# Three PSUM banks for ScalarE, four in one piece for VectorE, and maxima of two banks in one instruction

**Trace summary.** The page is one execution under the profiler, slowest core; times in us unless marked ns, Lnnn a source line. Parts: engine busy times, 40 slices in busy tenths (PEclk is TensorE's granted clock), DMA queues, the critical chain, the costliest instruction groups (busy, mean ns, idle before and its releaser), DMA issues.

```text
span 1161.3 us, 23849 instructions
## 1 busy us (share of the span) xinstructions
PE 993.8 (86%) x8068; PEld 445.5 (38%) x8068; DVE 902.2 (78%) x3451; ACT 717.2 (62%) x1308; POOL 188.8 (16%) x380
## 2 busy tenths in 40 slices
PE   5989999999989998766667767988899999988896
PEld 3433333333345565533334344443322222223445
DVE  5889898886456777799999996666689999956532
ACT  2166678776777787622333435568458787787772
POOL 3000010001111121133333332111000000011100
PEclk8689999999999999956668787899779999999998
DMA  5745422140223444201100020214221221212100
GB/s 184 222 83 165 130 81 74 55 121 20 64 84 122 143 141 156 84 27 38 56 19 19 1 65 1 86 64 152 86 91 66 82 73 49 65 55 93 47 10 19
DMA packets 83956, 92.69 MB, mean 80 GB/s; under 512 B 5821, under 2 KB 73596, under 8 KB 83708
## 3 DMA queue, kind: packets, MB, share of 16 engines
q1 hardware_dynamic: 83547, 90.64, 25.0%
q10 hardware_dynamic: 288, 0.52, 0.2%
HBM read 55.94 MB, written 38.19 MB: 81 GB/s over the span
## 4 chain that ended last, share of the span: by engine, by line
PE 52%; DVE 35%; issue 5%; ACT 4%; POOL 2%; DMA 1%; SPq 1%; POOLq 0%; DVEq 0%; ACTq 0%
PE o_bank L567 12%; PE d_bank L466 7%; DVE V L1085 6%; DVE TK L1121 4%; DVE TK L1116 4%; PE a_bank L525 4%; PE a_bank L675 3%; PE a_bank L516 3%; DVE V L1106 3%; PE d_bank L697 3%; DVE V8B L1111 3%; DVE XN L1190 3%; ACT P L854 2%; DVE STAT L1177 2%; PE a_bank L653 2%
## 5 line engine op out<-in xcount | busy, mean ns | idle before, releaser
L854 ACT ACTIVATE P<-a_bank 128x512 f32<-128x512 f32 (+1 forms) x832 | 443.9, 598 | 258.7 <-PE a_bank L541 99.1
L466 PE MATMUL d_bank<-KS,QS 64*128 64x512 bf16 x512 | 187.2, 412 | 17.9 <-DVE V L1085 8.9
L1082 DVE CUSTOM_DVE_ANT_0 JUNK<-d_bank,SHARE 128x512 bf16<-128x512 f32 x256 | 165.0, 687 | 20.7 <-PE d_bank L466 16.8
L1085 DVE TENSOR_REDUCE V<-d_bank 128x1 f32<-128x512 f32 x256 | 158.9, 682 | 13.9 <-PE d_bank L466 13.3
L567 PE MATMUL o_bank<-P,VW 128*18 128x512 f32 (+3 forms) x1536 | 155.6, 502 | 0.0
L516 PE MATMUL a_bank<-QS,KS 64*128 64x512 bf16 x512 | 145.6, 390 | 4.0 <-ACT P L854 3.3
L1450 POOL CAST MP<-V 128x16 bf16<-128x16 f32 x112 | 34.6, 309 | 647.0 <-DVE V L1082 207.2
L1091 DVE TENSOR_REDUCE V<-d_bank 128x4 f32<-128x308 f32 x192 | 81.9, 470 | 57.4 <-PE d_bank L475 57.4
L466 PEld LDWEIGHTS d_bank<-KS,QS 64*128 64x128 bf16 x512 | 43.3, 95 | 168.0 <-DVE V L1085 77.0
L475 PE MATMUL d_bank<-KC,QS 64*128 64x77 bf16 x1024 | 57.5, 208 | 56.9 <-DVE TK L1116 50.5
L475 PEld LDWEIGHTS d_bank<-KC,QS 64*128 64x128 bf16 x1024 | 35.4, 100 | 137.5 <-issue 66.6
(11 more groups left out here) (159 smaller groups left out, 1686.2 us busy)
## 6 DMA issues: line engine op xcount, KB each, us to landing
QS<-q_scr SPq DMA_DIRECT2D x112, 256.0 KB, 3.4
q_scr<-PARTS SPq DMA_DIRECT2D x28, 384.0 KB, 2.5
KS<-k_scr SPq DMA_DIRECT2D x32, 256.0 KB, 3.7
q_scr<-PARTS SPq DMA_DIRECT2D x28, 256.0 KB, 3.0
KS<-kw_scr SPq DMA_DIRECT2D x16, 256.0 KB, 4.9
q_scr<-PARTS SPq DMA_DIRECT2D x28, 128.0 KB, 3.3
k_scr<-PARTS SPq DMA_DIRECT2D x8, 384.0 KB, 3.2
W<-in_wts SPq DMA_DIRECT2D x8, 320.0 KB, 4.2
```

Of the source, the lines that this page charges most:

```text
L466: mm = pe.matmul(o[:, :], query_of(n, h)[:, qt * PT:qt * PT + PT], key_of(n, h), start=True, stop=True)
L854: act.activation(P[0:KP, i % 2, h, :], a_bank[t % 4][0:KP, :], ACT_EXP, scale=SCALE).then_inc(a_drained, 1)
L1082: mm = dve.tensor_tensor_reduce(JUNK[:, c % 2, :], ps[:, :], MASKN[:, qt, :], 1.0, LOW, ALU.add, ALU.max, o)
L1085: mm = dve.tensor_reduce(o, ps[:, :], AX.X, ALU.max)
```

**Starting point.**

| what | value |
|---|---|
| median of 3 runs | 1156.95 us (1153.17 to 1163.76) |
| the profiled execution, its own time | 1163.12 us |
| its span in the profile | 1161.3 us |
| TensorE busy | 993.8 us (86%) |
| VectorE busy | 902.2 us (78%) |
| ScalarE busy | 717.2 us (62%) |
| GpSimd busy | 188.8 us (16%) |
| L1085, unmasked self maxima on VectorE | 256 of 682 ns |
| L1082, masked self maxima on VectorE | 256 of 687 ns |
| L1091, cross maxima on VectorE | 192 of 470 ns |
| L854, exponentials on ScalarE | 832 of 598 ns |

**Reference program.**

```python
s = jnp.einsum('bqhd,bkhd->bhqk', q, k) * scale
s = jnp.where(mask, s, jnp.finfo(s.dtype).min)      # block 0 only
a = jax.nn.softmax(s, axis=-1)
o = jnp.einsum('bhqk,bkhd->bqhd', a, v)
...
x = x + gate * (o @ w_out)                          # then layer norm, the next attention or an MLP
```

**Change tried.** The ring of ScalarE goes from four banks to three. The ring of VectorE goes from three banks to four, allocated as one tensor, so that neighbouring banks can be read by one instruction. All waits for a free bank follow the new ring lengths. For unmasked self, window and plain cross attention, two maxima tiles that belong to the same half step and stand in neighbouring banks (not in the last and the first) are reduced by one `tensor_reduce` over both banks, which waits for both to be filled and then counts both as drained. Masked self-attention and the top-16 stage keep one instruction for each tile.

```diff
-        a_bank = [stack.enter_context(nc.psum_tensor(f"a_bank{i}", [PT, 512], f32)) for i in range(4)]
-        d_bank = [stack.enter_context(nc.psum_tensor(f"d_bank{i}", [PT, 512], f32)) for i in range(3)]
+        a_bank = [stack.enter_context(nc.psum_tensor(f"a_bank{i}", [PT, 512], f32)) for i in range(3)]
+        d_banks = stack.enter_context(nc.psum_tensor("d_banks", [PT, 4, 512], f32))
+        d_bank = [d_banks[:, i, :] for i in range(4)]
...
             # m_scores, and every other fill of a d_bank
-                since(pe, d_drained, i - 2)
-                o = d_bank[i % 3]
+                since(pe, d_drained, i - 3)
+                o = d_bank[i % 4]
...
             # t_scores (two banks, i and i + 1)
-                since(pe, a_drained, i - 2)
+                since(pe, a_drained, i - 1)
-                    o = a_bank[(i + 1 - e) % 4][0:KP, :]
+                    o = a_bank[(i + 1 - e) % 3][0:KP, :]
...
             # every other fill of an a_bank
-                since(pe, a_drained, i - 3)
+                since(pe, a_drained, i - 2)
...
+            def two_banks(n, c):
+                return not (att(n).get("topk") or att(n)["kind"] == SELF and att(n).get("mask")
+                            ) and D_OF["m", n, c] % 4 < 3
+
+            def reduce_two(n, c):
+                u, kind = n % 4, att(n)["kind"]
+                if c == 0:
+                    since(dve, max_split, n - 3)
+                i = d_next(("m", n, c))
+                d_next(("m", n, c + 1))
+                dve.wait_ge(d_filled, i + 2)
+                ps = d_banks[:, i % 4:i % 4 + 2, :]
+                if kind == SELF:
+                    qt, h = divmod(c, G)
+                    mm = dve.tensor_reduce(V8[:, u, qt, h:h + 2, 0], ps, AX.X, ALU.max)
+                elif kind == WINDOW:
+                    mm = dve.tensor_reduce(V8[:, u, :, c:c + 2, 0].rearrange("p t c -> p c t"),
+                                           ps.rearrange("p c (t k) -> p c t k", t=NT), AX.X, ALU.max)
+                else:
+                    o = V8[:, u, c // 2 * 2:c // 2 * 2 + 2, :, 0].rearrange("p t (r e) -> p e (t r)", e=E2)
+                    mm = dve.tensor_reduce(o, ps.rearrange("p e (j k) -> p e j k", j=G)[:, :, :, 0:LC], AX.X, ALU.max)
+                mm.then_inc(d_drained, 2)
...
             def slot(n, r, half):
-                for m, c in chunks(n, r, half):
-                    reduce(m, c)
+                wanted = chunks(n, r, half)
+                while wanted:
+                    m, c = wanted.pop(0)
+                    if (m, c + 1) in wanted and two_banks(m, c):
+                        reduce_two(m, c)
+                        wanted.remove((m, c + 1))
+                    else:
+                        reduce(m, c)
```

More of the change, by code:

```diff
@@ L524, in t_scores @@
                             rows = slice(e * HALF64, e * HALF64 + HALF64)
-                            mm = pe.matmul(a_bank[(i + 1 - e) % 4][:, :], ident[rows, :], mask[rows, kt, :],
+                            mm = pe.matmul(a_bank[(i + 1 - e) % 3][:, :], ident[rows, :], mask[rows, kt, :],
                                            start=False, stop=ident is IDX)
@@ L575, in turn_out @@
                 i = d_new(("out", n))
-                since(pe, d_drained, i - 2)
+                since(pe, d_drained, i - 3)
                 for qt in range(NT):
-                    mm = pe.transpose(d_bank[i % 3][:, qt * PT:qt * PT + PT], OTS[:, n // 2 % 2, qt * PT:qt * PT + PT],
+                    mm = pe.transpose(d_bank[i % 4][:, qt * PT:qt * PT + PT], OTS[:, n // 2 % 2, qt * PT:qt * PT + PT],
                                       IDF[:, :])
@@ L603, in turn_on @@
                 pe.wait_ge(d_drained, D_OF["out", ITEMS * PHASES[p - 1]["att"] + G * s + G - 1] + 1)
-                since(pe, a_drained, i - 3)
+                since(pe, a_drained, i - 2)
                 for t in range(NT):
-                    mm = pe.transpose(a_bank[i % 4][:, t * PT:t * PT + PT], ON[:, s, t, :], IDF[:, :])
+                    mm = pe.transpose(a_bank[i % 3][:, t * PT:t * PT + PT], ON[:, s, t, :], IDF[:, :])
                 mm.then_inc(a_filled, 1)
@@ L630, in turn_xn @@
                 i = a_new(("xn", p, s))
-                since(pe, a_drained, i - 3)
+                since(pe, a_drained, i - 2)
                 for t in range(NT):
-                    mm = pe.transpose(a_bank[i % 4][:, t * PT:t * PT + PT], XN[:, LN_NTH[p, s] % 2, t, :], IDF[:, :])
+                    mm = pe.transpose(a_bank[i % 3][:, t * PT:t * PT + PT], XN[:, LN_NTH[p, s] % 2, t, :], IDF[:, :])
                 mm.then_inc(a_filled, 1)
@@ L647, in project @@
                         i = d_new((what, p, s, side))
-                        since(pe, d_drained, i - 2)
-                        pe.matmul(d_bank[i % 3][:, :], w, h_of(p, s), start=True, stop=True).then_inc(d_filled, 1)
+                        since(pe, d_drained, i - 3)
+                        pe.matmul(d_bank[i % 4][:, :], w, h_of(p, s), start=True, stop=True).then_inc(d_filled, 1)
                 else:
                     i = a_new(("side", p, s, side))
-                    since(pe, a_drained, i - 3)
-                    pe.matmul(a_bank[i % 4][:, :], wt(name, side), h_of(p, s), start=True, stop=True
+                    since(pe, a_drained, i - 2)
+                    pe.matmul(a_bank[i % 3][:, :], wt(name, side), h_of(p, s), start=True, stop=True
                               ).then_inc(a_filled, 1)
@@ L658, in project_v @@
                 i = a_new(("v", p, s))
-                since(pe, a_drained, i - 3)
-                o = a_bank[i % 4]
+                since(pe, a_drained, i - 2)
+                o = a_bank[i % 3]
                 if bias:
@@ L673, in up @@
                     i = a_new(("up", p, s, c))
-                    since(pe, a_drained, i - 3)
-                    pe.matmul(a_bank[i % 4][:, :], wt(w1, c), h_of(p, s), start=True, stop=True
+                    since(pe, a_drained, i - 2)
+                    pe.matmul(a_bank[i % 3][:, :], wt(w1, c), h_of(p, s), start=True, stop=True
                               ).then_inc(a_filled, 1)
@@ L678, in up @@
                     i = d_new(("up", p, s, c))
-                    since(pe, d_drained, i - 2)
-                    pe.matmul(d_bank[i % 3][:, :], wt(w1, NT + c), h_of(p, s), start=True, stop=True
+                    since(pe, d_drained, i - 3)
+                    pe.matmul(d_bank[i % 4][:, :], wt(w1, NT + c), h_of(p, s), start=True, stop=True
                               ).then_inc(d_filled, 1)
@@ L702, in turn_context @@
                 i = a_new((what,))
-                since(pe, a_drained, i - 3)
+                since(pe, a_drained, i - 2)
                 for b in range(B):
-                    mm = pe.transpose(a_bank[i % 4][:, b * LC:b * LC + LC], src[:, b, :], IDF[0:LC, 0:LC])
+                    mm = pe.transpose(a_bank[i % 3][:, b * LC:b * LC + LC], src[:, b, :], IDF[0:LC, 0:LC])
                 mm.then_inc(a_filled, 1)
@@ L713, in context_key @@
                 i = a_new(("ctx_k", l))
-                since(pe, a_drained, i - 3)
-                pe.matmul(a_bank[i % 4][:, 0:B * LC], wt(kw, kc), src, start=True, stop=True).then_inc(a_filled, 1)
+                since(pe, a_drained, i - 2)
+                pe.matmul(a_bank[i % 3][:, 0:B * LC], wt(kw, kc), src, start=True, stop=True).then_inc(a_filled, 1)
             def context_value(l):
@@ L748, in setup @@
                     i = a_new(("vec",))
-                    pe.transpose(a_bank[i % 4][:, 0:N_VEC], VROW[0:N_VEC, :], IDF[0:N_VEC, 0:N_VEC]
+                    pe.transpose(a_bank[i % 3][:, 0:N_VEC], VROW[0:N_VEC, :], IDF[0:N_VEC, 0:N_VEC]
                                  ).then_inc(a_filled, 1)
@@ L755, in setup @@
                     i = d_new(("mod0",))
-                    modulation(d_bank[i % 3], range(2)).then_inc(d_filled, 1)
+                    modulation(d_bank[i % 4], range(2)).then_inc(d_filled, 1)
                     keep_busy(10)
@@ L765, in setup @@
                         i = a_new(("mask", kt))
-                        since(pe, a_drained, i - 3)
+                        since(pe, a_drained, i - 2)
                         for qt in range(NT):
-                            mm = pe.transpose(a_bank[i % 4][:, :].bitcast(bf16)[:, qt * PT:qt * PT + PT],
+                            mm = pe.transpose(a_bank[i % 3][:, :].bitcast(bf16)[:, qt * PT:qt * PT + PT],
                                               MASKN[:, qt, kt * PT:kt * PT + PT], IDB[:, :])
@@ L775, in setup @@
                         i = a_new(("gate", n))
-                        since(pe, a_drained, i - 3)
-                        pe.matmul(a_bank[i % 4][:, :], ONES[:, :], DIAG[:, n % 2, :, :].rearrange("p a b -> p (a b)"),
+                        since(pe, a_drained, i - 2)
+                        pe.matmul(a_bank[i % 3][:, :], ONES[:, :], DIAG[:, n % 2, :, :].rearrange("p a b -> p (a b)"),
```

(44 more changed lines are left out.)

6 lines of the change are left out of this document (3 added, 3 removed).

**Effect.** The edit cost 5.7% of the run time.

| kernel | median us | ratio to the kernel before, 95% interval |
|---|---|---|
| before | 1159.57 (4 runs) | |
| changed | 1225.68 (4 runs) | 1.0574 [1.0516, 1.0631] |

The change costs 66 us. It is spread unevenly. The table cuts both traces where ScalarE copies the last output tile of each attention; a row holds an attention and what is woven into it, so norms and MLPs of the block before sit in it too.

The account below looks back on a forecast made before the run. No engine had much room in the unmasked self stage, so hand-overs decide. Unmasked 13 us less about 7 (6), masked 6, cross and window 6: about 18 us longer, predicted 1175 us, range 1150 to 1198.

Parts of the forecast that it names:

- The main cause: ScalarE's ring: with three banks a scores pair waits for the last pair's first exponential, beginning 0.6 us later in unmasked self-attention.
- tens: TensorE's wait for ScalarE, 3.3 us before, should grow to tens of us.
- 0.1 us for each of 64 masked steps: Masked self-attention: six matmuls to a pair and less exposure to ScalarE's shorter ring, so 6 us longer.
- 0.2 us for each of 64 unmasked steps: Unmasked self-attention: 13 us longer from ScalarE's ring; the new wait hides where VectorE held TensorE already.
- 1.5 us for each of four cross and window stages: Cross and window stages outside top-16: 6 us longer in all; VectorE has slack there.
- 7 us for VectorE: Unmasked self-attention: about 7 us comes back from VectorE, leaving 6 us of the 13 us loss.
- VectorE's gain: Unmasked self-attention: two-bank maxima save 0.07 to 0.1 us on each of perhaps 90 pairs, 6 to 9 us of VectorE time.
- The strongest rival way: Both self stages: VectorE sets the pace, 15 us come off, ScalarE's wait hides, 1142 us; faster by over 1% given 0.15.

**Why the prediction got the side and not the size.**

The forecast was slower, 1175 us in a range to 1198; measured were 1225.68 us beside 1159.57 us. Slower was right, and 18 us stand against 66.

**The main cause, rightly named.** The loss comes from ScalarE's ring, one bank shorter. With three banks a pair of score tiles needs at least the first exponential of the pair just before; with four only the last one of the pair before that. The kernel before with this one wait made longer, and nothing else, took 1215.92 us beside 1162.67, 53 us more; with all the waits of a ring of three on ScalarE's side it took 1236.72 us, 74 us more. Exponentials over half their columns, 0.38 us instead of 0.59, cut the distance between changed and old kernel from 66 to 29.5 us. So the loss hangs on the time from a filled bank to its release. TensorE's waits for exponentials in the self stages went from 3.3 to 31.3 us; the forecast said "tens".

**The step that failed: the sizes of the terms.** The forecast took 0.1 us for each of 64 masked steps (6 us), 0.2 us for each of 64 unmasked steps (13 us), 1.5 us for each of four cross and window stages (6 us), nothing for tiles that fill one bank alone, and took off 7 us for VectorE. With only the wait of the pair made longer, the masked stage lost 24 us and the four cross and window stages together 21 us: these two terms were too small by a factor of three to four. The unmasked stage lost 11 us, so that term was about right. Four things were missed:

- The masked stage was called less exposed for its six matmuls to a pair. But ScalarE gets the pair's first tile only after the mask matmuls (the kernel signals it there), and where nothing is woven in only two maxima matmuls stand before the next pair. Where a single tile is woven in, the next pair needs both exponentials. How much each of these takes is not measured. And a late pair costs more than its idle time: the neighbouring maxima matmul, which else runs beside it on the other half of the rows, runs alone. One such half step took 1.34 us, an undisturbed one 0.97, with no idle time shown. The stage's 21 us are 13.6 us more wait for exponentials, 10.6 us more busy TensorE and 3.2 us less wait for VectorE.
- The wait is not for one exponential but for all that ScalarE does before it. After an MLP that is a table load of 1.28 us; the pair behind it waited 1.97 us in the changed kernel and not at all in the old one. What all these loads cost is not isolated. The Trainium skill, "ScalarE: Activation LUTs", section "What ACT_TABLE_LOAD costs", measures about 1283 ns for the load, and the trace agrees. The forecast had no term for it.
- The single fills (layer norms, projections, the four MLP tiles, turned maxima) also lost a bank: 74 less 53, some 21 us, where the forecast had nothing.
- VectorE's side was to take 7 us off; what it gave is not clear of the noise, as told below.

**A second-order loss, seen but not isolated.** In the last cross stage the granted clock of TensorE was 1.00 before and 0.89 after, a mean between the two levels of 1.2 and 2.4 GHz, and TensorE was busy 88.0 us instead of 77.0 for the same 715 matmuls. It was idle for 17 us of 105 in that stage, before for 10 us of 87. The stage lost 18 us; with the pair's wait alone it lost 7 us at a clock of 0.96. The Trainium skill, "TensorE: Matmul & The Clock Gate", section "What's actually happening", says that the throttled state is the default and activity releases it; the rows of this stage agree, while the masked stage kept its clock (0.99 and 1.00) in spite of its waits. How much of the 18 us is clock and how much is wait stays open.

**VectorE's gain, put too high.** The forecast was 6 to 9 us of VectorE time in the unmasked stage, some 7 us of it gained in the end, from 0.07 to 0.1 us saved by each pair. The 256 single maxima of that stage were 158.9 us of VectorE time; with 94 pairs and 68 singles they were 113.3 and 43.5 us, 2.1 us less, about 0.02 us a pair. Singles in a row begin 0.62 us apart though each is 0.68 us long, so one of 1.22 us saves next to nothing. VectorE's whole busy time fell by 10.1 us, most of it outside that stage. And the new rings without the two-bank instruction took 1.0575 times the kernel before, with it 1.0574: no gain that these intervals, half a per cent to each side, can tell. A likely reason, not isolated, is that the first of two tiles must wait for the second, which stands behind the scores pair that ScalarE holds up. With three banks for VectorE, and four for ScalarE, the instruction cost 39 us. The fourth bank for VectorE came out 8 us better by the medians (1236.72 to 1228.70 us, both with ScalarE's ring three deep), within the noise. In the top-16 stage it only moved waits: TensorE's wait there for VectorE's ring fell from 43.6 to 15.2 us, those for GpSimd's split maxima and for the layer norm rose to 14.3 and 15.8 us, and the stage went from 215.7 to 214.2 us.

**The strongest rival way** (VectorE sets the pace in both self stages, 1142 us) did not come: both stages got longer, by 21 and 7 us.

**What to carry to other kernels.**

Before a bank is taken from a ring, find the longest job its drainer ever has ahead of a release (here a table load and an exponential), not the typical one; a ring filled two tiles at a time that has three banks frees up only in the middle of the pair before. The price per late fill can be more than its wait where neighbouring matmuls share the array, so sum over the length of the step and not over the idle time. An instruction that reads two banks takes both out of the ring at once: here, with three banks, it lost 39 us while VectorE's busy time fell by 7 us, and with four it made no difference that could be told.

**What the runs showed of the hardware.**

- A late matmul of 64 rows separates a pair that would start 0.01 us apart and run side by side; the loss, 0.37 us in the half step shown, appears as busy time of TensorE.
- A change of ScalarE's table took 1.28 us and no more: its last activation before ended at 397.76 us, the load ran from 397.78, the exponential began at 399.07.
- In the last cross stage, with one bank less and TensorE idle 17 us instead of 10, the granted clock went from 1.00 to 0.89; the same 715 matmuls were busy 11 us longer.
- The two-bank maximum read 1024 columns across the border of two banks in 1.22 us, 0.54 us more than the 0.68 us for 512 columns in one bank; no cost of the border shows in this, though no run isolates it.
